# Row maxima as a 1025th score column, the s2 row copied to SBUF, and a new order of work, in a four-layer graph kernel

### What does this kernel compute?

```python
# layer 0: logits = Ax^T + Ay + A_xy, leaky_relu, mask, softmax, attention @ feat, W_1/W_2, elu
# layer 2
e = (Wh @ a1)[:, :, None] + (Wh @ a2)[:, None, :]
masked = jnp.where(adj > 0, e, NEG_BIG)
attention = softmax(masked, axis=-1)
h = elu(attention @ Wh)
# layer 3
e = Wh1 + swapaxes(Wh2, 1, 2)                 # s1 of the row, s2 of the column
e = where(e >= 0, e, ALPHA * e)
attention = softmax(where(adj > 0, e, NEG_INF), axis=2)
h = elu(attention @ Wh)
```

### What was edited?

The score buffers become 1032 columns wide, and `best` writes its maximum into column 1024. In layers 0 and 3 the leaky ReLU runs over 1025 columns, so it treats the maximum too, and a ScalarE copy of one column with scale -1 makes the shift; VectorE's `less` is gone there. In layer 2 `less` is one operation on a negated s1 that is made once a layer. The s2 row is turned in two halves of 512 columns, each in one bank of its own; ScalarE or VectorE copies each half into SBUF (in the place of `part_hi`), and `best` of layers 2 and 3 reads it there. The table of costs, the head starts and the price on VectorE are new, so the order of the instructions and the engine of the copies are new throughout. Two dependencies are added, of `q_hi` and `vals` on the last use of what they overwrite.

```diff
+    SW = N + 8
-        scores = nc.alloc_sbuf_tensor_at("scores", [P, SCORES, N], F32, offset=at)
+        scores = nc.alloc_sbuf_tensor_at("scores", [P, SCORES, SW], F32, offset=at)
+            s2_row.append(nc.alloc_sbuf_tensor_at(f"s2_row{k}", [P, N], F32, offset=at))
...
-        HEAD_START = (163, -7, 67, 0, 87, -50, 10, -5)
-        DVE_PRICE = 0.5
+        HEAD_START = (137, 69, 142, 74, 119, -143, -70, 362)
+        SETUP_LEAD = 355.0
+        DVE_PRICE = 0.24
...
-                step("s2", k, L, after=[("vals_out", k, L, g) for g in range(len(GROUPS))], takes=("bank", (k, L, "s2"), 2), until=[("best", k, L, t) for t in range(T)])
+                for h in range(H):
+                    step("s2", k, L, h, after=[("vals_out", k, L, g) for g, r in enumerate(GROUPS) if h in {t // TH for t in r}], takes=("bank", (k, L, "s2", h), 1), until=[("s2_out", k, L, h)])
+                    step("s2_out", k, L, h, after=[("s2", k, L, h)])
...
+            def s2_out(k, L, h):
+                act.wait_ge(*made("s2", k, L, h))
+                act.activation(half_of(s2_row[k], h), bank_of(k, L, "s2", h), ACT.Copy).then_inc(*signal("s2_out", k, L, h))
...
             def leaky(k, L, t):
-                p = scores_of(k, L, t)
+                p = scores_and_top(k, L, t)
...
-                act.activation(p, p, ACT.Prelu, bias=s1_col[k][:, t:t + 1], alpha=ALPHA).then_inc(*signal("leaky", k, L, t))
+                act.activation(p, p, ACT.Prelu, bias=s1_col[k][:, t:t + 1], alpha=ALPHA).then_inc(*act_s.done("leaky_row", k, L, t))
+                act.wait_ge(*act_s.last())
+                act.activation(shift_by[k][:, t:t + 1], top_of(k, L, t), ACT.Copy, scale=-1.0).then_inc(*signal("leaky", k, L, t))
...
-                logit = pair_of(k, "logits", t) if L == "att0" else pair_of(k, L, "s2")
-                dve.tensor_tensor_reduce(scores_of(k, L, t), logit.rearrange("p b n -> p (b n)"), mask[k][:, t, :], 1.0, LOWEST,
-                                         ALU.add, ALU.max, top[k][:, t:t + 1]).then_inc(*signal("best", k, L, t))
+                logit = pair_of(k, "logits", t).rearrange("p b n -> p (b n)") if L == "att0" else s2_row[k][:]
+                dve.tensor_tensor_reduce(scores_of(k, L, t), logit, mask[k][:, t, :], 1.0, LOWEST,
+                                         ALU.add, ALU.max, top_of(k, L, t)).then_inc(*signal("best", k, L, t))
...
-                dve.tensor_scalar(less[k][:, at], top[k][:, at], -1.0, s1_col[k][:, at], ALU.mult, ALU.subtract).then_inc(*dve_s.done("less_top", k, L, t))
-                dve.wait_ge(*dve_s.last())
-                if L == "att2":
-                    dve.tensor_tensor(shift_by[k][:, at], less[k][:, at], s1_col[k][:, at], ALU.add).then_inc(*signal("less", k, L, t))
-                else:
-                    dve.scalar_tensor_tensor(shift_by[k][:, at], less[k][:, at], ALPHA, less[k][:, at], ALU.mult, ALU.min).then_inc(*signal("less", k, L, t))
+                dve.scalar_tensor_tensor(shift_by[k][:, at], s1_minus[k][:, at], top_of(k, L, t), s1_col[k][:, at],
+                                         ALU.subtract, ALU.add).then_inc(*signal("less", k, L, t))
```

More of the change, by code:

```diff
@@ L73, in build @@
         at = (nc.sbuf_base + 31) // 32 * 32
-        sb("scores_place", [P, SCORES * N + 8])
-        scores = nc.alloc_sbuf_tensor_at("scores", [P, SCORES, N], F32, offset=at)
-        scores_r = nc.alloc_sbuf_tensor_at("scores_r", [P, SCORES, N], F32R, offset=at)
+        sb("scores_place", [P, SCORES * SW + 8])
+        scores = nc.alloc_sbuf_tensor_at("scores", [P, SCORES, SW], F32, offset=at)
+        scores_r = nc.alloc_sbuf_tensor_at("scores_r", [P, SCORES, SW], F32R, offset=at)
         gru_hn_at = (nc.sbuf_base + 31) // 32 * 32
@@ L94, in build @@
         hT_lo = [sb(f"hT_lo{k}", [P, N], F32R) for k in SLOTS] * PAIRS
-        part_hi, part_lo, gru_r, gru_z = [], [], [], []
+        part_hi, part_lo, gru_r, gru_z, s2_row = [], [], [], [], []
         for k in SLOTS:
@@ L103, in build @@
             part_lo.append(nc.alloc_sbuf_tensor_at(f"part_lo{k}", [P, N], F32R, offset=at + 4 * N))
+            s2_row.append(nc.alloc_sbuf_tensor_at(f"s2_row{k}", [P, N], F32, offset=at))
             gru_z.append(nc.alloc_sbuf_tensor_at(f"gru_z{k}", [P, N], F32, offset=at + 4 * N))
         part_hi, part_lo, gru_r, gru_z = part_hi * PAIRS, part_lo * PAIRS, gru_r * PAIRS, gru_z * PAIRS
+        s2_row = s2_row * PAIRS
         sum_hi, vals, vals_r, sum_lo, h_nat, h_nat_r = [], [], [], [], [], []
@@ L127, in build @@
         s1_col = [sb(f"s1_col{k}", [P, T]) for k in SLOTS] * PAIRS
-        top = [sb(f"top{k}", [P, T]) for k in SLOTS] * PAIRS
-        less = [sb(f"less{k}", [P, T]) for k in SLOTS] * PAIRS
+        s1_minus = [sb(f"s1_minus{k}", [P, T]) for k in SLOTS] * PAIRS
         shift_by = [sb(f"shift_by{k}", [P, T]) for k in SLOTS] * PAIRS
@@ L208, in build @@
             "stats": {"DVE": 0.8}, "mean_var": {"DVE": 0.33}, "rstd": {"POOL": 1.4}, "shift": {"DVE": 0.2},
-            "h_nat": {"ACT": 0.8, "DVE": 0.6}, "turn": {"PE": 0.23}, "hT": {"ACT": 0.5, "DVE": 0.6},
+            "h_nat": {"ACT": 0.8, "DVE": 0.6}, "turn": {"PE": 0.38}, "hT": {"ACT": 0.5, "DVE": 0.6},
             "hT_split": {"DVE": 1.15}, "nat_split": {"DVE": 1.06}, "q": {"PE": 0.7}, "q_hi": {"ACT": 0.59}, "q_lo": {"DVE": 0.67},
             "vals": {"PE": 0.45}, "vals_out": {"ACT": 0.36, "DVE": 0.34}, "s1": {"DVE": 0.42}, "own": {"PE": 0.9}, "own_out": {"ACT": 0.52, "DVE": 0.6},
-            "s2": {"PE": 0.46}, "logits": {"PE": 1.48}, "best": {"DVE": 1.18}, "less": {"DVE": 0.36}, "leaky": {"ACT": 1.06}, "probs": {"ACT": 1.05},
-            "pturn": {"PE": 0.23}, "keep": {"ACT": 0.5, "DVE": 0.61}, "weigh": {"PE": 0.9}, "mixed": {"DVE": 0.6},
+            "s2": {"PE": 0.35}, "s2_out": {"ACT": 0.5, "DVE": 0.6}, "logits": {"PE": 1.48}, "best": {"DVE": 1.18}, "less": {"DVE": 0.22}, "leaky": {"ACT": 1.32}, "probs": {"ACT": 1.05},
+            "pturn": {"PE": 0.37}, "keep": {"ACT": 0.5, "DVE": 0.61}, "weigh": {"PE": 0.9}, "mixed": {"DVE": 0.6},
             "elu": {"ACT": 0.54}, "x": {"DVE": 1.4},
@@ L217, in build @@
             "h_less_n": {"DVE": 0.61}, "z_part": {"DVE": 0.7}, "state": {"DVE": 0.66}, "state_hi": {"ACT": 0.65, "DVE": 0.45},
-            "state_lo": {"DVE": 0.61, "POOL": 1.6}, "back": {"PE": 0.23}, "nat_hi": {"ACT": 0.5, "DVE": 0.6}, "nat_lo": {"DVE": 0.6},
+            "state_lo": {"DVE": 0.61, "POOL": 1.6}, "back": {"PE": 0.35}, "nat_hi": {"ACT": 0.5, "DVE": 0.6}, "nat_lo": {"DVE": 0.6},
             "x_gru": {"DVE": 0.6}, "setup": {"PE": 0.4}, "setup_out": {"DVE": 0.5}}
@@ L265, in list_attention_steps @@
         def list_attention_steps(k, L):
+            user_of_vals = {"att0": ("weigh", k - 2, "att3", T - 1, H - 1) if k >= 2 else None, "att2": None, "att3": ("weigh", k, "att2", T - 1, H - 1)}[L]
             for g, r in enumerate(GROUPS):
                 weights = [("setup_out", "v0")] if L == "att0" else [("setup_out", "v23"), ("setup_out", "W3")]
-                step("vals", k, L, g, after=[("hT", k, L, h) for h in sorted({t // TH for t in r})] + weights, takes=("bank", (k, L, "vals", g), 1), until=[("vals_out", k, L, g)])
+                step("vals", k, L, g, after=[("hT", k, L, h) for h in sorted({t // TH for t in r})] + weights + [user_of_vals], takes=("bank", (k, L, "vals", g), 1), until=[("vals_out", k, L, g)])
                 step("vals_out", k, L, g, after=[("vals", k, L, g)])
@@ L273, in list_attention_steps @@
                     step("q", k, h, after=[("hT_split", k, L, h), ("setup_out", "g0")], takes=("bank", (k, "q", h), 1), until=[("q_lo", k, h)])
-                    step("q_hi", k, h, after=[("q", k, h), ("setup_out", "v0"), ("setup_out", "v23")])
+                    step("q_hi", k, h, after=[("q", k, h), ("setup_out", "v0"), ("setup_out", "v23"), ("best", k - 2, "att3", T - 1) if k >= 2 else None])
                     step("q_lo", k, h, after=[("q_hi", k, h)])
@@ L282, in list_attention_steps @@
                     step("logits", k, t, after=[(s, k, h) for s in ("q_hi", "q_lo") for h in range(H)], takes=("bank", (k, "logits", t), 2), until=[("best", k, L, t)])
-                step("best", k, L, t, after=[("logits", k, t) if L == "att0" else ("s2", k, L), ("mask", k, t), ("best", k, L, t - 1) if t else None],
+                step("best", k, L, t, after=([("logits", k, t)] if L == "att0" else [("s2_out", k, L, h) for h in range(H)]) + [("mask", k, t), ("best", k, L, t - 1) if t else None],
                      takes=("scores", (k, L, t), 1), until=[("pturn", k, L, t, h) for h in range(H)])
-                step("less", k, L, t, after=[("best", k, L, t), ("s1", k, L)])
-                if L != "att2":
+                if L == "att2":
+                    step("less", k, L, t, after=[("best", k, L, t), ("s1", k, L)])
+                else:
                     step("leaky", k, L, t, after=[("best", k, L, t), ("s1", k, L)])
```

(43 more changed lines are left out.)

### What does the profiler show before the change?

The page is one execution under the profiler, slowest core; times in us unless marked ns, Lnnn a source line. Parts: engine busy times, 40 slices in busy tenths (PEclk is TensorE's granted clock), DMA queues, the critical chain, the costliest instruction groups (busy, mean ns, idle before and its releaser), DMA issues.

```text
span 1245.6 us, 22912 instructions
## 1 busy us (share of the span) xinstructions
PE 1136.1 (91%) x7796; PEld 1013.0 (81%) x7796; DVE 955.7 (77%) x2509; ACT 831.6 (67%) x1236; POOL 489.0 (39%) x251
## 2 busy tenths in 40 slices
PE   4789999889998999899989879999998999989997
PEld 3678888877887889797888779887798788878987
DVE  4994687786777888867877878897579688577887
ACT  2465675855857678585755757885566767456887
POOL 4530012990018920389101794496001694011000
PEclk9799999999999999999989888999999999999999
DMA  9000210003000310004000130010030010000001
GB/s 310 31 1 1 84 53 1 19 18 135 2 1 1 103 67 2 1 2 169 1 2 1 38 133 1 2 35 1 1 136 1 1 35 2 1 1 1 2 2 34
DMA packets 30225, 44.53 MB, mean 36 GB/s; under 512 B 3361, under 2 KB 21921, under 8 KB 30113
## 3 DMA queue, kind: packets, MB, share of 16 engines
q1 hardware_dynamic: 27696, 42.48, 9.6%
q10 hardware_dynamic: 2416, 0.59, 0.2%
HBM read 38.87 MB, written 4.19 MB: 35 GB/s over the span
## 4 chain that ended last, share of the span: by engine, by line
PE 71%; DVE 14%; issue 7%; ACT 6%; SPq 1%; DMA 1%; DVEq 0%; POOL 0%; ACTq 0%
PE psum L665 24%; PE psum L682 14%; PE psum L538 10%; PE psum L543 7%; PE psum L545 6%; PE psum L544 6%; PE psum L615 3%; DVE scores L958 3%; ACT turned L781 1%; DVE gru_r L1032 1%; ACT scores L775 1%; DVE stats L885 1%; ACT h_nat L739 1%; PE psum L623 1%; SPq L1132 1%
## 5 line engine op out<-in xcount | busy, mean ns | idle before, releaser
L665 PE MATMUL psum<-vals,turned 128*128 128x129 f32 x3072 | 424.2, 285 | 16.9 <-ACT turned L781 10.9
L665 PEld LDWEIGHTS psum<-vals,turned 128*128 128x128 f32 x3072 | 384.6, 196 | 29.3 <-ACT turned L781 8.4
L958 DVE CUSTOM_DVE_ANT_0 scores<-psum,mask 128x1024 f32<-128x1024 f32 x192 | 234.1, 1220 | 51.3 <-PE psum L538 33.2
L775 ACT ACTIVATE scores<-scores,shift_by 128x1024 f32<-128x1024 f32 x192 | 219.3, 1148 | 25.4 <-DVE shift_by L968 14.3
L1089 POOL TENSOR_SCALAR mask<-adj_in 128x1024 bf16<-128x1024 int32 x53 | 196.7, 3711 | 70.6 <-DVE top L958 63.9
L781 ACT ACTIVATE turned<-psum 128x512 f32<-128x512 f32 x309 | 174.9, 593 | 65.2 <-PE psum L538 63.8
L1081 POOL TENSOR_SCALAR rstd<-mean_var 128x4 f32<-128x4 f32 x64 | 14.0, 218 | 518.4 <-DVE mean_var L891 500.0
L538 PE MATMUL psum<-ident_r,scores_r 128*128 128x128 f32 x1536 | 183.4, 258 | 20.9 <-ACT scores L775 14.2
L1094 POOL TENSOR_SCALAR edges<-adj_in 128x1024 fp32r<-128x1024 int32 x52 | 194.0, 3745 | 8.0 <-DVE mask L872 7.1
L768 ACT ACTIVATE scores<-scores,s_col 128x1024 f32<-128x1024 f32 x128 | 146.4, 1149 | 56.6 <-DVE top L958 53.0
L538 PEld LDWEIGHTS psum<-ident_r,scores_r 128*128 128x128 f32 x1536 | 155.6, 143 | 28.2 <-ACT scores L775 11.1
(11 more groups left out here) (141 smaller groups left out, 1952.0 us busy)
## 6 DMA issues: line engine op xcount, KB each, us to landing
adj_in<-in_adj SPq DMA_DIRECT2D x32, 1024.0 KB, 9.0
xs<-in_x SPq DMA_DIRECT2D x16, 256.0 KB, 3.1
out_x<-h_nat SPq DMA_DIRECT2D x16, 256.0 KB, 2.4
raw_w_hh<-in_L_gnn_w_hh SPq DMA_DIRECT2D x1, 192.0 KB, 9.2
raw_weight<-in_L_gnn_weight SPq DMA_DIRECT2D x1, 192.0 KB, 9.5
raw_w_ih<-in_L_gnn_w_ih ACTq DMA_DIRECT2D x1, 192.0 KB, 9.6
raw_W<-in_L_gnn_W ACTq DMA_DIRECT2D x2, 64.0 KB, 6.1
w_vals<-in_L_gnn_W ACTq DMA_DIRECT2D x2, 64.0 KB, 9.3
```

The lines of the kernel that those rows point to most:

```text
L665: m = pe.matmul(acc(k, L, t), tile_of(turned_of(k, L, t), i), vals[k][:, i, 0:VW], start=t % 2 == 0 and i == 0, stop=i == T - 1, skip_grou ...
L775: act.activation(p, p, ACT.Exp, bias=shift_by[k][:, t:t + 1]).then_inc(*signal("probs", k, L, t))
L958: dve.tensor_tensor_reduce(scores_of(k, L, t), logit.rearrange("p b n -> p (b n)"), mask[k][:, t, :], 1.0, LOWEST, ALU.add, ALU.max, top[k ...
```

### How long did it take before?

| | |
|---|---|
| median of three runs | 1245.71 us (1242.72 to 1246.55) |
| the profiled execution, own time / span | 1248.28 us / 1245.6 us |
| mean granted TensorE clock | 0.966 of full speed |
| busy: TensorE, VectorE, ScalarE, GpSimd | 1136.1, 955.7, 831.6, 489.0 us |
| chain that ended last | TensorE 71%, VectorE 14%, issue 7%, ScalarE 6% |
| `best`, x192 on VectorE | 234.1 us, and 15.8 us for reading its maxima |
| `less`, first operation x192 | 39.4 us |
| `less`, second operation, layers 0 and 3 x128 / layer 2 x64 | 31.5 us / 10.2 us |

### What was predicted before the run?

The prediction took TensorE as the bound, busy for 1136.1 of 1245.6 us, and expected about 14 us of its 109.5 us idle time to go: 1245.7 - 14 = 1232 us, range 1211 to 1250 us.

### What happened to the run time?

Run time went down by 1.3%.

| | before | after |
|---|---|---|
| median | 1246.13 us | 1229.18 us (1228.03 to 1231.78, 4 runs) |
| ratio of after to before | | 0.9865, 95% interval 0.9828 to 0.9901 |
| span of the profiled execution | 1245.6 us | 1226.2 us |

The before column is measured beside after, on the same chip. The head of the page of the kernel after, which answers to the earlier trace rows: busy time of each engine, share of the span, instructions.

The account below looks back on a forecast made before the run.

Parts of the forecast that it names:

- That the s2 row in SBUF is free or helps by its banks: Layers 2 and 3: 32 half-row copies cost about 19 us, `best` gains nothing from SBUF, two of six banks come free.
- The wait that the banks should have shortened: `best` sat idle 33.2 us behind a turning product, put down partly to a want of banks; no size of gain given.
- VectorE ends near 905 us busy: VectorE loses both small `less` operations in layers 0 and 3, one in layer 2, and ends near 905 us busy.
- the lighter load that was to shorten the chains behind VectorE: VectorE's lighter load shortens the chains behind it, though most of the saved 50 us lies off the path.
- The cost on ScalarE: ScalarE gets 128 one-column copies at about 0.18 us, 23 us in all, against 24.1 us of exponentials waiting for `shift_by`.
- The rival: Column copy between leaky ReLU and exponential makes TensorE wait for ScalarE; half of 23 us comes through, 1257 us; slower 0.16.
- The 14 us out of TensorE's idle time: About 14 us of the 109.5 us in which TensorE stands still go; its busy time stays unchanged.

### Why was the prediction right, and which steps missed?

The forecast was 1232 us in 1211 to 1250 us, faster. Measured: 1229.18 us against 1246.13 us. The direction and the number held, but two of its steps missed and a third left a term out, and that 1232 us came out so close is in part luck: the maxima were worth more than the 14 us forecast, and a loss that was not in the sum took some 16 us of it back.

**The main cause.** What makes the kernel faster is the maxima in the 1025th column, that is the shifts of layers 0 and 3 gone from VectorE and halved in layer 2, together with the new constants of the scheduler (the head start of each graph, the lead of the setup, the price on VectorE and the costs of turning products). With the maxima and the new constants but the s2 row left in PSUM the kernel took 1215.65 us, a ratio of 0.9739, twice the gain of the whole change. With the new constants alone the ratio was 1.0032, with the maxima in the old order 0.9980, with all new operations and the old constants 0.9988. So the constants do nothing alone, and neither do the maxima in the old order; the maxima without the copy in an order made with the old constants were not run. With the new constants held and orders made anew, the maxima take the ratio from 1.0032 to 0.9739 without the s2 copy, and from 0.9982 to 0.9865 with it.

**That the s2 row in SBUF is free or helps by its banks: missed.** The forecast gave the maxima no gain from SBUF and 19 us of copies, mostly off the path, and hoped for the two freed banks. With the copies and reads from SBUF added at a fixed order to the 1215.65 us kernel it took 1239.89 us, with its orders made for the copy (the change) 1229.18 us. The copies measured 20.5 us of VectorE in the fixed order, close to the 19 us of the sum, but together with the reads from SBUF they were not off the path: the kernel took 27 us more by the ratio, ScalarE's leaky ReLU waited 43.0 us for maxima instead of 32.0 us, and TensorE waited 24.4 us for exponentials instead of 15.6 us. The term that the sum did not have is in the maxima: 1321 ns on average in the change where those from PSUM took 1217 ns, 13 us over 128 of them, with single ones of 2.28 us while GpSimd was at work. What the copies and what the longer maxima cost in kernel time was not separated. The wait that the banks should have shortened, 33.2 us of maxima behind TensorE's turning products, was 23.8 us in the change and 31.3 us with the row held in PSUM. But it was also 23.7 us in the fixed-order kernel, which copies the row and holds the banks as long as before, so this is not shown to come from the banks. In orders made anew without the maxima, the copy did not cost anything (1.0032 without it, 0.9982 with it), which one order against another cannot tell from luck of the order.

The Trainium skill, GPSIMD Engine Reference, § 8 Key points, says that GpSimd shares its SBUF interfaces with VectorE and that VectorE instructions with two SBUF inputs contend. The traces agree, at 1.21 us for the maximum with one input in PSUM against 2.05 us with two in SBUF, both during mask work of GpSimd. Not every such maximum was slow: in the change 16 of the 45 that ran beside work of GpSimd on whole tiles took over 1.5 us and none of the other 83 did, and from 358 to 387 us the median of eight was 1221 ns beside mask work. What tells the slow ones apart stays open.

**"VectorE ends near 905 us busy": missed.** It ended at 965.0 us. The sum of removed and added operations was right to a few us (81.1 us of small operations gone, 13.9 us back, 11 of the 32 copies on VectorE). It left out that the scheduler, with less to do on VectorE and a lower price on it, gives it other work: 139 copies of turned tiles and not 75, 43 us, and the 13 us of longer maxima; the 13 us that remain are in small groups, most of it other copies out of PSUM that moved to VectorE as well. So the lighter load that was to shorten the chains behind VectorE did not show in its sum, and what became shorter is the way from the maximum to the exponential. That shift of copies is not what brings the gain: with the price alone put back VectorE fell to 939.5 us and the kernel took 1233.72 us, within the interval of the change.

**The cost on ScalarE: right.** The column copy was put at 0.18 us and 23 us in all; it measured 203 ns and 26.0 us. Against it, the exponentials' 24.1 us of waiting for shifts fell to 10.3 us, the 9.8 us of layers 0 and 3 to none, as forecast. With the old shifts in the change, in an order made anew for them, they waited 29.1 us and the kernel took 1246.30 us. The rival, in which this copy makes ScalarE the limit, did not come: TensorE's wait for exponentials was 14.2 us before and 14.5 us after. In the order of before, with the maxima as a column and nothing else, it rose to 19.1 us, and that kernel was still not slower.

**The 14 us out of TensorE's idle time: right in size, one term missing.** Idle time fell by 12.1 us. No wait was named that the 14 us came from, and the one wait of TensorE that was, 14.2 us for exponentials, did not shrink. Of the 12.1 us, 5.9 us went in the first 50 us of the kernel; with the new constants and the old operations TensorE starts as well and the kernel is slower than before, so a good start is not enough. The other 7.3 us of span are busy time of unchanged products, which the forecast had put at nothing. The granted clock averaged 0.966 before and 0.974 after. From 25 to 50 us, where TensorE was busy for 16.17 us before and for 20.98 us after, it was 0.73 and 1.00. At the two levels of 1.2 and 2.4 GHz a mean of 0.966 is an estimated 85 us at the low one, a mean of 0.974 is 64 us. How much of the 7.3 us the clock makes, and how much products that overlap more, is open. The Trainium skill, TensorE: Matmul & The Clock Gate, Part 1, calls the throttled state the default that activity releases; the stretch from 25 to 50 us agrees, while in the first 25 us the rows show 1.00 in both kernels with TensorE busy for 10.03 and 11.10 us.

**What stays open.** The order itself is worth something: with the eight head starts moved by 1 to 3 us the change took 1237.75 us, some 6 us more by the ratio, and the intervals overlap. Whether the maxima need new constants at all, and which of them, the head starts, the lead of the setup or the costs of the turning products, was not separated; only the price was, and it is not the one. That was with the copied row in the kernel. What the freed time of VectorE gives and what the shorter way from a maximum to its exponential gives was not separated either. Putting the old shifts into the order of the change gave 1256.89 us; that says that this order has no room for them, not that an order made for them would cost as much, which was 1246.30 us.

### What carries over to other kernels?

Judge a bundle of changes part by part in orders made anew: here one part was worth 33 us with its constants and the other took 16 us of it back. Before an operand is copied from PSUM to SBUF to free banks, count what reads it: an operation with two SBUF inputs beside a busy GpSimd can take nearly twice as long, and it is the maximum of the durations, not the median, that shows it. With a statically scheduled kernel a test in the old order can hide nearly all of a relief: here the maxima gave 2.5 us in the order made without them, and 33 us in one made anew with the new constants. Making the order anew is no guarantee either, as the whole change with the old constants gave nothing.

### What did the runs show of the hardware?

The same VectorE maximum over 128x1024 took 1187 to 1226 ns in all 192 cases with one input in PSUM, and 1192 to 2284 ns in 128 cases with both inputs in SBUF; the medians were the same, 1217 and 1218 ns. All 16 of the 128 that took over 1.5 us overlapped work of GpSimd on a whole tile, and 29 others that did so took 1.32 us at most. A ScalarE operation over one column took 203 ns, and 1025 columns took 1148 ns where 1024 took 1149 ns.
